# A pre-norm decoder layer on one core: layer norm of batches 1 to 3 and the context values moved into the pair loop, value bias added to the head outputs

### Which function is being tuned?

```python
def _L0_attn_ref(x, W_Q, b_Q, W_K, b_K, W_V, b_V, W_O, b_O):      # 16 heads of 64
    Q = jnp.einsum('btd,hkd->bthk', x, W_Q) + b_Q
    K = jnp.einsum('btd,hkd->bthk', x, W_K) + b_K
    V = jnp.einsum('btd,hkd->bthk', x, W_V) + b_V
    attn = jax.nn.softmax(jnp.einsum('bqhk,bshk->bhqs', Q, K) / sqrt(64), axis=-1)
    out_h = jnp.einsum('bhqs,bshk->bqhk', attn, V)
    return jnp.einsum('bqhk,hdk->bqd', out_h, W_O) + b_O
...
x = x + _L0_attn_ref(_layernorm(x), ...)
x = x + _L0_xattn_ref(_layernorm(x), ctx, ctx, ...)   # keys, values: ctx @ W.T + b; ctx 154 tokens
x = x + _L0_ffn_ref(_layernorm(x), ...)
```

### Which lines change?

- Ahead of the loop only batch 0 is normalised, and only the first 256 columns of each of the query, key and value weights are split. The loads are reordered, with separate semaphores, and those weights are loaded in two parts.
- In steps -2 and -1 the context's keys are computed into banks 0 to 3 and 7 and written as f32 (`k_raw`), the rest of the weights is cast on ScalarE, and GpSimd subtracts their low parts and splits the keys ahead of its first probability work.
- Steps 0 to 7 have a `turn` each in `bank_p`: centring (0, 2, 4) and variance (1, 3, 5) of batches 1 to 3, the context's values (6, 7). GpSimd finishes the normalisation (`norm_1`, after pairs 1, 3, 5), splits the output weights in quarters (after pairs 0, 2, 4, 6) and the values (after pair 8).
- The value bias is added where the turned outputs of a pair are split (`out_high`, `out_low`), in place of the matmuls with W_O.

```diff
@@ -240,7 +242,9 @@
         W_LOADS = 4
         X_LOADS = 3
-        OTHER_LOADS = 18
+        OTHER_LOADS = 11
+        FIRST = 256
+        TURN_FREE = (2, 3, 5, 6, 8, 9, 10, 14)
         G_TILES = ((0, TT - KT), (TT - KT, TT))
@@ -268,22 +272,28 @@
         @block.sync
         def _(sp):
-            for b in range(B):
-                sp.dma_start(xT[:, b * T:(b + 1) * T], x[:, b * T:(b + 1) * T]).then_inc(loaded_x if b else loaded_x0, 16)
-                if b == 0:
-                    sp.dma_start(cst[:, :], consts).then_inc(loaded_x0, 16)
+            sp.dma_start(xT[:, 0:T], x[:, 0:T]).then_inc(loaded_x0, 16)
+            sp.dma_start(cst[:, :], consts).then_inc(loaded_x0, 16)
+            sp.dma_start(biases[:, :, :], bias_qkv).then_inc(loaded_x0, 16)
             for j, w in enumerate((wq, wk, wv)):
-                sp.dma_start(w_raw[:, j, :], w).then_inc(loaded_w, 16)
...
+                sp.dma_start(w_raw[:, j, 0:FIRST], w[:, 0:FIRST]).then_inc(loaded_wa, 16)
+            sp.dma_start(ctx_sb[:, 0:B * 128], ctx_main).then_inc(loaded_c, 16)
+            sp.dma_start(xw_k[:, :, :], xwk).then_inc(loaded_c, 16)
+            sp.dma_start(xb_qk[:, :, :], xbqk).then_inc(loaded_c, 16)
+            sp.dma_start(xw[:, 0, :], xwv).then_inc(loaded_c, 16)
+            sp.dma_start(xbv_row[:, :], xbv).then_inc(loaded_c, 16)
+            sp.wait_ge(setup, 1)
+            sp.dma_start(ctx_sb[:, B * 128:].rearrange("p (b k) -> p b k", b=B)[:, :, 0:SL],
+                         ctx_left).then_inc(loaded_c, 16)
+            for j, w in enumerate((wq, wk, wv)):
+                sp.dma_start(w_raw[:, j, FIRST:], w[:, FIRST:]).then_inc(loaded_w, 16)
+            for b in range(1, B):
+                sp.dma_start(xT[:, b * T:(b + 1) * T], x[:, b * T:(b + 1) * T]).then_inc(loaded_x, 16)
+            sp.dma_start(wo_raw, wo).then_inc(loaded_wo, 16)
...
@@ -341,16 +346,48 @@
             pool.memset(eps[:, :], EPS).then_inc(setup, 1)
-            pool.wait_ge(loaded_w, 16 * W_LOADS)
             pool.wait_ge(setup, 4)
-            pool.tensor_copy(w_hi[:, 2, :], w_raw[:, 2, :]).then_inc(w_pool, 1)
-            pool.wait_ge(w_pool, 1)
-            pool.tensor_tensor(w_lo[:, 2, :], w_raw[:, 2, :], w_hi[:, 2, :], ALU.subtract).then_inc(w_pool, 1)
-            pool.wait_ge(w_pool, 2)
-            pool.tensor_copy(wo_hi[:, :, :], wo_raw).then_inc(w_pool, 1)
-            pool.wait_ge(w_pool, 3)
-            pool.tensor_tensor(wo_lo[:, :, :], wo_raw, wo_hi[:, :, :], ALU.subtract).then_inc(w_pool, 1)
-
+            for j in range(3):
+                pool.wait_ge(w_hi_done, 4 + j)
+                pool.tensor_tensor(w_lo[:, j, FIRST:], w_raw[:, j, FIRST:], w_hi[:, j, FIRST:],
+                                   ALU.subtract).then_inc(w_pool, 1)
+
+            rows = slice(4 * XD, 8 * XD)
+            for g in range(XG):
+                pool.wait_ge(key_raw, 2 * XG)
+                pool.wait_ge(w_pool, 3)
+                if g:
+                    pool.wait_ge(key_parts, 2 * g)
+                pool.tensor_copy(k_stack[:, g, :], k_raw[:, g, :]).then_inc(key_parts, 1)
+                pool.wait_ge(key_parts, 2 * g + 1)
+                pool.tensor_tensor(k_stack[rows, g, :], k_raw[rows, g, :], k_stack[rows, g, :],
+                                   ALU.subtract).then_inc(key_parts, 1)
+
+            pool.wait_ge(key_parts, 2 * XG)
+
+            def split_wo(part):
+                cols = slice(2 * part, 2 * part + 2)
+                pool.wait_ge(loaded_wo, 16)
+                pool.tensor_copy(wo_hi[:, cols, :], wo_raw[:, cols, :]).then_inc(w_pool, 1)
+                pool.wait_ge(w_pool, 3 + 2 * part + 1)
+                pool.tensor_tensor(wo_lo[:, cols, :], wo_raw[:, cols, :], wo_hi[:, cols, :],
+                                   ALU.subtract).then_inc(w_pool, 1)
+
+            def norm_1(b):
+                pool.wait_ge(ln1_scaled, b)
+                pool.tensor_tensor(ln1_c[:, :], ln1_c[:, :], ln_rs[:, :], ALU.mult).then_inc(ln1_pool, 1)
+                pool.wait_ge(ln1_pool, 3 * b - 2)
+                pool.tensor_copy(xn_hi[:, b, :], ln1_c[:, :]).then_inc(ln1_pool, 1)
+                pool.wait_ge(ln1_pool, 3 * b - 1)
+                pool.tensor_tensor(xn_lo[:, b, :], ln1_c[:, :], xn_hi[:, b, :], ALU.subtract).then_inc(ln1_pool, 1)
+
+            def split_values():
+                pool.wait_ge(turn_free, TURN_FREE[7])
+                for n, o in enumerate((xv, xvl)):
+                    raw = v_raw[:, n, :].rearrange("p (b h d) -> p b h d", b=B, h=XH)
+                    pool.tensor_copy(o[:, :, :, 0, :], raw).then_inc(val_parts, 1)
+                    pool.wait_ge(val_parts, 2 * n + 1)
+                    pool.tensor_tensor(o[:, :, :, 1, :], raw, o[:, :, :, 0, :], ALU.subtract).then_inc(val_parts, 1)
             def low_parts(n, h):
                 for half in range(2):
@@ -362,6 +399,12 @@
             for n in range(NP):
                 low_parts(n, 0)
                 low_parts(n, 1)
+                if n in (1, 3, 5):
+                    norm_1((n + 1) // 2)
+                if n in (0, 2, 4, 6):
+                    split_wo(n // 2)
+                if n == 8:
+                    split_values()
             pool.wait_ge(loaded, 16 * OTHER_LOADS)
@@ -410,39 +453,51 @@
                 act.wait_ge(act_ln3, 4 * b + 3)
                 act.activation(ln_rs[:, :], ln_lg[:, :], ACT.Exp, scale=-0.5).then_inc(act_ln3, 1)
-            def weight_high(j):
-                act.activation(w_hi[:, j, :], w_raw[:, j, :], ACT.Copy).then_inc(w_hi_done, 1)
+            def weight_high(j, cols):
+                act.activation(w_hi[:, j, cols], w_raw[:, j, cols], ACT.Copy).then_inc(w_hi_done, 1)
             act.preload_act_table_set("natural_log_exp_and_others")
-            for b in range(B):
-                act.wait_ge(pe_ln, b + 1)
-                act.activation(ln1_sq[:, b, :], ps[:, b, :], ACT.Square).then_inc(act_ln, 1)
-            act.wait_ge(loaded_w, 16 * W_LOADS)
-            weight_high(0)
-            weight_high(1)
+            act.wait_ge(pe_ln, 1)
+            act.activation(ln_sq[:, :], ps[:, 0, :], ACT.Square).then_inc(act_ln, 1)
+            act.wait_ge(loaded_wa, 16 * 3)
+            for j in range(3):
+                weight_high(j, slice(0, FIRST))
             act.wait_ge(setup, 4)
-            act.wait_ge(pe_ln, 2 * B)
-            act.activation(ln1_lg, ps[:, 4:8, :], ACT.Ln, bias=eps[:, :]).then_inc(act_ln, 1)
-            act.wait_ge(act_ln, B + 1)
-            for b in range(B):
-                act.activation(ln1_rs[:, b, :], ln1_lg[:, b, :], ACT.Exp, scale=-0.5).then_inc(act_ln, 1)
-
-
-            act.wait_ge(loaded, 16 * OTHER_LOADS)
-            for g in range(XG):
+            act.wait_ge(pe_ln, 2)
+            act.activation(ln_lg[:, :], ps[:, 1, :], ACT.Ln, bias=eps[:, :]).then_inc(act_ln, 1)
+            act.wait_ge(act_ln, 2)
+            act.activation(ln_rs[:, :], ln_lg[:, :], ACT.Exp, scale=-0.5).then_inc(act_ln, 1)
+
+            def keys_out(g):
                 act.wait_ge(ctx_k, g + 1)
-                act.activation(k_stack[:, g, 0:512], ps[0:XR, 4 + g, :], ACT.Identity,
-                               bias=xb_qk[:, 1, g:g + 1]).then_inc(key_hi_done, 1)
-            act.wait_ge(ctx_k, XG + 1)
-            for g in range(XG):
-                act.activation(k_stack[:, g, 512:640], ps[0:XR, 0, 128 * g:128 * g + 128], ACT.Identity,
-                               bias=xb_qk[:, 1, g:g + 1]).then_inc(key_hi_done, 1)
-            act.wait_ge(ctx_v, 1)
-            act.activation(xv[:, :, :, 0, :], ps[:, 1, :].rearrange("p (b h d) -> p b h d", b=B, h=XH),
-                           ACT.Copy).then_inc(val_hi_done, 1)
-            for b in range(B):
-                act.activation(xvl[:, b, :, 0, :], ps[:, 2, 0:128].rearrange("p (h d) -> p h d", h=XH), ACT.Copy,
-                               scale=batch_mask[:, b:b + 1]).then_inc(val_hi_done, 1)
+                act.activation(k_raw[:, g, 0:512], ps[0:XR, g, :], ACT.Identity,
+                               bias=xb_qk[:, 1, g:g + 1]).then_inc(key_raw, 1)
+
+            def left_keys_out():
+                act.wait_ge(ctx_k, XG + 1)
+                for g in range(XG):
+                    act.activation(k_raw[:, g, 512:640], ps[0:XR, 7, 128 * g:128 * g + 128], ACT.Identity,
+                                   bias=xb_qk[:, 1, g:g + 1]).then_inc(key_raw, 1)
+
+            def turn(i):
+                if not 0 <= i < len(TURN_FREE):
+                    return
+                act.wait_ge(turn_done, i + 1)
+                if i in (0, 2, 4):
+                    if i:
+                        act.wait_ge(ln1_pool, 3 * i // 2)
+                    act.activation(ln_sq[:, :], bank_p, ACT.Square).then_inc(turn_free, 1)
+                    act.activation(ln1_c[:, :], bank_p, ACT.Copy).then_inc(turn_free, 1)
+                elif i in (1, 3, 5):
```

(197 more changed lines are left out.)

### What did one profiled run look like?

One profiled execution on the slowest core, in us unless ns is written; L12 is line 12 of the kernel. 1 busy time (PEld: TensorE's weight loads), 2 busy tenths in 40 slices (PEclk: granted clock), 3 DMA queues, 4 the chain that ended last, 5 costly groups with the idle time before them and its releaser, 6 DMA issues.

```text
span 688.0 us, 17234 instructions
## 1 busy us (share of the span) xinstructions
PE 598.7 (87%) x7252; PEld 339.7 (49%) x7252; DVE 458.4 (67%) x723; ACT 363.5 (53%) x560; POOL 347.0 (50%) x267
## 2 busy tenths in 40 slices
PE   6769999999999999999999999777778898854795
PEld 2414666655666556665666553233445555521231
DVE  1857787877878778787787244777666676474432
ACT  3525665556655566555665414367658576524540
POOL 3206767666676666767667800047565655600000
PEclk9859999999999999999999999879999999855598
DMA  8023323233232332323324000000000000000001
GB/s 292 1 60 80 81 61 94 62 79 78 64 94 60 81 77 65 94 58 83 72 70 94 1 1 0 1 4 2 2 2 1 3 2 1 2 0 1 0 15 46
DMA packets 32878, 32.42 MB, mean 47 GB/s; under 512 B 5313, under 2 KB 30754, under 8 KB 32802
## 3 DMA queue, kind: packets, MB, share of 16 engines
q1 hardware_dynamic: 32802, 31.33, 18.2%
HBM read 5.04 MB, written 1.05 MB: 9 GB/s over the span
## 4 chain that ended last, share of the span: by engine, by line
PE 57%; DVE 15%; POOL 13%; issue 10%; ACT 3%; DMA 1%; POOLq 0%; SPq 0%; DVEq 0%; ACTq 0%
PE ps L1012 54%; POOL r L390 7%; DVE m_q L761 6%; POOL xn_lo L390 4%; PE ps L1156 2%; POOL xlog_lo L383 2%; DVE parts L717 2%; DVE xe L717 1%; DMA xT<-in_x 1%; DVE r L970 1%; DVE r L801 1%; POOL r L359 1%; PE ps L1112 1%; ACT r L644 0%; DVE r L796 0%
## 5 line engine op out<-in xcount | busy, mean ns | idle before, releaser
L359 POOL TENSOR_TENSOR r<-r 128x1024 f16<-128x1024 f32 x128 | 239.7, 1894 | 132.2 <-ACT r L479 132.2
L761 DVE TENSOR_REDUCE m_q<-ps 128x2 f32<-128x1024 f32 x128 | 156.2, 1221 | 60.4 <-PE ps L1012 60.3
L1012 PE MATMUL ps<-r 96*128 96x64 f16 (+3 forms) x1536 | 159.2, 263 | 9.5 <-ACT r L571 4.8
L479 ACT ACTIVATE r<-ps 128x1024 f32<-128x1024 f32 x128 | 126.3, 1011 | 67.5 <-PE ps L1012 67.5
L1012 PEld LDWEIGHTS ps<-r 96*128 96x128 f16 (+3 forms) x1536 | 71.9, 102 | 79.3 <-ACT r L571 12.8
L1012 PE MATMUL ps<-v_hi,r 128*128 128x65 f16 x2048 | 103.9, 194 | 0.4 <-POOL r L359 0.4
L1012 PEld LDWEIGHTS ps<-v_hi,r 128*128 128x128 bf16 (+1 forms) x2048 | 97.9, 97 | 7.9 <-issue 6.8
L1012 PE MATMUL ps<-v_lo,r 128*128 128x64 f16 x1024 | 99.7, 192 | 0.0
L1012 PEld LDWEIGHTS ps<-v_lo,r 128*128 128x128 bf16 x1024 | 93.5, 98 | 0.2
L831 DVE TENSOR_REDUCE xm<-ps 128x64 bf16<-128x1024 f32 x40 | 49.0, 1224 | 46.3 <-PE ps L1012 45.9
L383 POOL TENSOR_TENSOR xlog_lo<-xlog,xlog_hi 128x64 f16<-128x64 f32 x40 | 12.2, 305 | 110.9 <-ACT xlog L561 110.9
(11 more groups left out here) (189 smaller groups left out, 1012.8 us busy)
## 6 DMA issues: line engine op xcount, KB each, us to landing
r<-parts SPq DMA_DIRECT2D x96, 128.0 KB, 2.5
r<-xe SPq DMA_DIRECT2D x96, 128.0 KB, 2.4
xT<-in_x SPq DMA_DIRECT2D x4, 256.0 KB, 4.4
r<-m_row SPq DMA_DIRECT2D x64, 1.0 KB
out_T<-xT SPq DMA_DIRECT2D x4, 256.0 KB
r<-in_wq SPq DMA_DIRECT2D x1, 512.0 KB, 6.3
r<-in_wk SPq DMA_DIRECT2D x1, 512.0 KB, 7.1
r<-in_wv SPq DMA_DIRECT2D x1, 512.0 KB, 8.0
```

The source lines that it names most:

```text
L359: pool.tensor_tensor(prob_lo[:, h, tiles, :], prob[:, h, tiles, :], prob_hi[:, h, tiles, :], ALU.subtract).then_inc(lo_pool, 1)
L479: act.activation(prob[:, h, 2 * half:2 * half + 2, :], st[half], ACT.Exp, scale=DH ** -0.5).then_inc(exp_done[half], 1)
L761: dve.tensor_reduce(m_q[:, slot, :, q], ps[:, 5:7, :], AX_X, ALU.max).then_inc(max_done, 1)
L1012: return pe.matmul(o, lhsT, rhs, start=start, stop=stop, skip_group_check=True)
```

### How long did it take before?

| | us |
|---|---|
| median of 3 runs (lowest, highest) | 688.64 (688.16, 690.85) |
| profiled execution, its own time | 689.91 |
| its span in the trace | 688.0 |
| TensorE busy (share of the span) | 598.7 (87%) |
| VectorE busy | 458.4 (67%) |
| ScalarE busy | 363.5 (53%) |
| GpSimd busy | 347.0 (50%) |

### What was expected?

The pair loop was taken as bound by TensorE, 307.9 us busy of 310.5. Saving 20 us and giving back 7.5, 1.5, 2.5 and 1.5 us left 7 us, so 681.5 us, range 674 to 688.5 us.

### Faster or slower?

Run time stayed within half a per cent, down by 0.48%.

| | before | after |
|---|---|---|
| median of 6 runs (lowest, highest), us | 690.06 (688.16, 691.34) | 686.51 (686.05, 687.01) |
| ratio, 95% interval | | 0.9952 [0.9934, 0.9969] |
| span in the trace, us | 688.0 | 685.2 |

A forecast was written before the change was run, and what follows sets the result against it.

The forecast's parts named there:

- The start: Ahead of the pair loop: with only batch 0 prepared, the first projection starts near 13.5 us, saving 20 us.
- The fill: In the loop's fill: four large key matmuls (5.3 us) plus leftovers, mostly hidden in TensorE's idle time, cost 1.5 us.
- GpSimd's split of the keys: Ahead of GpSimd's first probability work: about 8 us of work against a few us of slack, a 2.5 us stall.
- The turns: In the loop, where TensorE has no room: six centring and variance matmuls and the context values cost 7.5 us.
- waits for the shared bank: In eight turns of the loop: projections wait for the bank to be evicted after each turn, 1.5 us.
- The strongest way to the other side: In the loop: GpSimd falls behind and repeatedly stalls TensorE, 14 us more, ending at 695 us; chance of slower 0.11.

### Why the prediction missed the size: direction and start as forecast, the gain less than half

The measured gain is 0.48% (690.06 to 686.51 us); forecast were 681.5 us, 7 us or 1.0% less than before, in a range of 674 to 688.5 us. The time lies in the range, but a change within 0.5% had been given a chance of only 0.15. The cause in sum: the changed kernel starts its pair loop 19.6 us earlier, is 20.5 us ahead after the fill, and gives back 17.9 us of that in the eight steps that follow. 6.6 us of it go in a wait for GpSimd and a low clock behind it, 11.3 us in TensorE work put into a loop that TensorE already fills.

- **The start, forecast 20 us.** It held. The first projection went from 33.50 to 13.92 us. Only one centring and one variance matmul of 2.1 us and six elementwise passes of 0.4 to 0.7 us stand ahead of it.
- **The fill, forecast 1.5 us longer.** It came out 0.9 us shorter: at the second transpose of the row maxima the lead was 20.5 us. The key matmuls went into TensorE's idle time, and the fill had a granted clock of 1.00 where the kernel before had 0.50 in its own, with 12.91 us busy of 16.30 against 11.56 of 17.50. The Trainium skill, "TensorE: Matmul & The Clock Gate", Part 1, describes a gate that passes half of the clock's pulses to an engine that has been idle and all of them to a busy one. These two fills agree with it; a stretch of the kernel with every turn matmul issued twice does not, with a clock of 0.50 from 130 to 134 us though TensorE counts as busy in all of it, and there the measurement decides.
- **GpSimd's split of the keys, forecast 2.5 us.** This is the step that failed most: it cost 6.6 us. The four casts (0.72 us) and subtractions (1.39 us) took 9.2 us with their gaps, for 8 forecast, and could only start at 30.11 us, once ScalarE had written the last keys. The first exponential was ready at 32.27 us and its low part began at 39.41: 7.1 us late, against 2.8 us of slack, since TensorE reached the first values at 38.9 us and would have needed two low parts (3.8 us) by then. That left TensorE empty for 4.1 us, up to 43.22 us. The forecast had the work nearly right and did not place it in time beside the moment when TensorE needs its result. It also priced no clock: from 43.2 to 48.6 us TensorE worked at a granted clock of 0.50, 2.5 us more. With the split moved behind pairs 9 to 12 the step with the wait took 12.2 us and not 18.5, the split cost 0.5 us where it went, and the kernel took 682.0 us at the median, 4.5 us less than with the change alone. Not all of the 6.6 us came back: the clock was low in the step before instead, which took 1.4 us longer, so the two steps together went from 29.1 to 24.2 us. That the wait brought the low clock behind it is therefore not shown.
- **The turns (the matmuls for batches 1 to 3 and the context's values, one group in each of the loop's first eight steps), forecast 7.5 us of matmuls and 1.5 us of waits for the shared bank.** That they can't hide was right, the size was not: 11.3 us, and none of it as a wait for the bank. A turn of the layer norm cost 1.1 to 1.2 us (steps of 11.87 and 12.00 us for 10.78), near the forecast's 0.95; with the six layer-norm turns left out the steps returned to 10.78 us and the kernel to 680.0 us, and with each of their matmuls issued twice these steps grew by another 0.86 us. The mis-sized term is the context's values: 3.4 us for the seventh turn and 1.05 us for the eighth, where the forecast's 7.5 us leave 1.8 us for both. Each of their five tiles is a pair of matmuls, one over 128 rows and one over the single row of the bias, 0.41 us each. Without the single-row matmuls these two steps together shrank by 2.7 us. The trace of the kernel before has the same price; its pairs stand there 0.83 us apart:

```profile
26.95 0.48 PE L1012 MATMUL ps<-xbv_row,cst 1*128 1x128 f32 x2
27.36 0.49 PE L1012 MATMUL ps<-xw,ctx_sb 128*128 128x128 f32 x2
27.78 0.48 PE L1012 MATMUL ps<-xbv_row,cst 1*128 1x128 f32 x2
```

- **The strongest way to the other side** was that GpSimd, late from the start, would stall TensorE again and again. It did so once. Later it kept up: from 47.2 to 141 us it was busy 68.93 of 93.80 us, and TensorE waited for nothing there. A late start of an engine with slack in every step is paid once.

The sum with measured terms, from the starts of these transposes, one in each step, in the two traces: 19.6 + 0.9 - 6.6 - 11.3 = 2.6 us, which is the lead of 2.65 us that the changed kernel holds from the tenth of them to the end of the loop; the spans differ by 2.8 us. GpSimd reads the keys from SBUF, and the program has it wait for all eight of ScalarE's writes of them, the last of which ended at 30.05 us. The Trainium skill, "Trainium Kernel Development and Optimization", Key Constraints, says that GpSimd can't access PSUM; no run here tests that.

What stays open: why and in which runs the clock falls. A low stretch came in the step ahead of the first values in all four kernels that had the split moved, the layer-norm turns left out or the turn matmuls doubled, and in the changed kernel itself not. The kernel with the split of the keys moved shows mean granted clocks of 0.936 and 0.943 in otherwise equal runs, 4 to 5 us apart. No run here was made to steer that.

### What carries over to other kernels?

Work moved from a prologue into a loop costs nothing only on an engine that idles at that place; where the loop's engine is 99% busy, every moved matmul is paid in full, and what counts is the difference between its price in the prologue and in the loop. That price can stand in the trace before, if the same matmuls run there. For work that goes ahead of a pipeline's first product, write down the time at which it can start, its end, and the time at which the bottleneck engine needs what comes behind it; deferring it to steps with slack removed the wait of 4.1 us and cost 0.5 us there, and the kernel gained 4.5 us at the median. Count short matmuls by number, not by size.

### What did the hardware show that was not expected?

- The granted clock was 0.50 in the 5.4 us behind a wait of 4.1 us, which made 6.6 us of it. Behind a wait of 2.5 us it was 0.50 with the turn matmuls doubled and 1.00 with the layer-norm turns left out.
- The clock also fell in the midst of work: with the turn matmuls doubled it was 0.50 from 127.9 to 134.7 us, over the last of the short f32 matmuls of the seventh turn and behind them, and 0.52 from 117 to 120 us behind that turn with the split of the keys moved, though TensorE counted as busy all the time. That these matmuls cause it is not shown: with the single-row ones left out the clock stayed at 1.00 there in two kernels, but so it did with them in the changed kernel and in the one without the layer-norm turns.
- f32 matmuls of 128 columns went 0.41 us apart where a 128-row and a 1-row matmul alternate on one output, and 0.29 us apart (1.16 us for four) where only the 128-row ones follow each other.
